# Normalised rows moved from GpSimd to VectorE, router sums re-ordered, one expert block fewer

## What was changed

The rows of the second batch and the normal rows are computed by VectorE. The weights of a token's four choices are found by matching expert numbers instead of slot numbers, so this match no longer needs the slot sums; it and the sums move to other units and to places behind the masks of the scores. Two filler matmuls of TensorE at the start go. The last pair has one block (63 in all).

```diff
+    blocks_of = lambda r: range(1 if r == PAIRS - 1 and BLOCKS_MAX % 2 else 2)
...
 # GpSimd
-            def second_rows(tiles):
-                for t in tiles:
-                    pool.tensor_scalar(xr[1][:, t - TB, :], accB[:, t, :], mv[:, t, 0:1], rstd[:, 1, t:t + 1],
-                                       ALU.subtract, ALU.mult).then_inc(rows_of_b1, 1)
...
-            def normal_rows(n):
-                if n in XN_UNITS:
-                    p = XN_UNITS.index(n)
-                    for t in (2 * p, 2 * p + 1):
-                        pool.tensor_scalar(accA[:, t, :], accB[:, t, :], mv[:, t, 0:1], rstd[:, 0, t:t + 1],
-                                           ALU.subtract, ALU.mult).then_inc(normal, 1)
...
-            def choice(n):
-                if n == RANKS + 1:
+            def name_choice(n):
+                if n == LOGITS + 1:
+                    pool.wait_ge(masked, 1)
+                    pool.tensor_tensor(route[:, 1, :, 0:E], route[:, 2, :, 0:E],
+                                       order_t[:, :].unsqueeze(1).to_broadcast([P, NT, E]), ALU.mult).then_inc(named, 1)
+            def weigh_choice(n):
+                if n == RANKS:
                     pool.wait_ge(chosen_done, 1)
                     pool.tensor_tensor(match, match, route[:, 0, :, 0:E].unsqueeze(2).to_broadcast([P, NT, TOPK, E]),
                                        ALU.mult).then_inc(weighed, 1)
...
                 for job in first_jobs:
                     weights(job, it)
+                weigh_choice(n)
                 if n >= 0:
                     q_sin(n, it)
...
                         first_powers(1)
                         q_sin(n, it)
-                        second_rows(range(TB, TB + 2))
                         q_lo(n, it)
-                        second_rows(range(TB + 2, NT))
                     weights(job, it)
...
-                normal_rows(n)
 # TensorE
             last.then_inc(cx_mm, 1)
-            keep_busy(2)
...
-                    pe.wait_ge(normal, 2 * v + 2)
+                    pe.wait_ge(ln_step, LN["xn", 2 * v + 1])
...
-                    for j in range(2):
+                    for j in blocks_of(r):
 # VectorE
+            def rms_rows(b):
+                ve.wait_ge(ln_pow, b + 1)
+                for t in tiles_of(b):
+                    did(ve.tensor_scalar(xr[b][:, t - b * TB, :], accB[:, t, :], mv[:, t, 0:1], rstd[:, 1, t:t + 1],
+                                         ALU.subtract, ALU.mult), "xr", t)
+            def normal_rows(n):
+                if n in XN_UNITS:
+                    p = XN_UNITS.index(n)
+                    ve.wait_ge(ln_pow, B + 1)
+                    for t in (2 * p, 2 * p + 1):
+                        did(ve.tensor_scalar(accA[:, t, :], accB[:, t, :], mv[:, t, 0:1], rstd[:, 0, t:t + 1],
+                                             ALU.subtract, ALU.mult), "xn", t)
...
                         rope_sum(q, it)
                         k_lo(k, it)
+                        rms_rows(1)
...
                     guests(n, 4)
+                    route_m(n)
                     for ch in chs[:2]:
                         chunk(ch, it)
                     z_part(n, it)
                     route_1(n)
-                    route_2(n)
...
                 for ch in k_last:
                     k_lo(ch, it)
+                normal_rows(n)
                 z_part(n, it)
...
             def route_0(n):
                 if n == LOGITS + 1:
+                    for t in range(NT):
+                        last = ve.max(top8[:, t, :], route[:, 1, t, 0:E])
+                    then(last)
+                    then(ve.memset(top8[:, :, TOPK:8], -BIG))
                     match_out(range(0, 4))
+                if n == RANKS:
+                    ve.wait_ge(named, 1)
+                    for t in range(NT):
+                        last = ve.max(topE[:, t, :], biased[:, t, :])
+                    then(last)
+                    ve.tensor_tensor(match, biased.unsqueeze(2).to_broadcast([P, NT, TOPK, E]),
+                                     topE[:, :, 0:TOPK].unsqueeze(3).to_broadcast([P, NT, TOPK, E]),
+                                     ALU.is_equal).then_inc(chosen_done, 1)
                 if n == RANKS + 1:
+                    for s in (4, 8, 16):
+                        shift_add(s)
...
+            def route_m(n):
+                if n == RANKS:
                     ve.wait_ge(weighed, 1)
...
             def route_3(n):
...
-                if n == LOGITS:
-                    for t in range(NT):
-                        last = ve.max(top8[:, t, :], route[:, 1, t, 0:E])
...
-                if n == RANKS:
-                    for s in (4, 8, 16):
-                        shift_add(s)
-                if n == RANKS + 1:
-                    ve.tensor_tensor(match, dest.unsqueeze(2).to_broadcast([P, NT, TOPK, E]), ...
```

More of the change, by code:

```diff
@@ L86, in attention_pair_moe_kernel @@
     ROW = D + 1 + 2 * TOPK
+    blocks_of = lambda r: range(1 if r == PAIRS - 1 and BLOCKS_MAX % 2 else 2)
+    USED = [sum(1 for r in range(SHARED, PAIRS) if j in blocks_of(r)) for j in range(2)]
     DENSE, MOE = HALF + 9, HALF + 13
@@ L193, in attention_pair_moe_kernel @@
         for key in ([("stats", t) for t in tiles] + [("mean_var", t) for t in tiles] +
-                    [(what, b) for what in ("var", "eps")] + [("xr", t) for t in tiles if b == 0]):
+                    [(what, b) for what in ("var", "eps")] + [("xr", t) for t in tiles]):
             LN[key] = len(LN) + 1
+    for t in range(NT):
+        LN["xn", t] = len(LN) + 1
     for b in range(B):
@@ L261, in attention_pair_moe_kernel @@
         bn_t = sb("block_numbers", 1)
+        order_t = sb("expert_numbers", E)
+        topE_t = sb("experts_top", NT * 8)
         cws_t = sb("slot_weights", 8)
@@ L358, in attention_pair_moe_kernel @@
         route = rt_t[:, :].rearrange("p (w t e) -> p w t e", w=3, t=NT)
+        topE = topE_t[:, :].rearrange("p (t e) -> p t e", t=NT)
         top8 = small_t[:, 0:NT * 8].rearrange("p (t e) -> p t e", t=NT)
@@ L375, in attention_pair_moe_kernel @@
         bias_added, table_in = sem("bias_added"), sem("table_loaded")
-        rows_of_b1, normal = sem("second_rows"), sem("normal_rows")
         cx_mm, cx_ev = sem("const_turned"), sem("const_kept")
@@ L393, in attention_pair_moe_kernel @@
         matched = sem("slots_matched")
-        ones_done, chosen_done, weighed = sem("ones_ready"), sem("choice_matched"), sem("choice_weighed")
+        ones_done, named, chosen_done, weighed = (
+            sem(n) for n in ("ones_ready", "choice_named", "choice_matched", "choice_weighed"))
         rt_exp, idx_done, rows_done, et_done = sem("router_exp"), sem("dest_ready"), sem("rows_ready"), sem("blocks_ready")
@@ L566, in _ @@
                 for j in range(2):
-                    sp.wait_ge(y_out[j], 16 * (PAIRS - SHARED))
+                    sp.wait_ge(y_out[j], 16 * USED[j])
                     sp.dma_start(macc[j][:, b * TB:(b + 1) * TB, :],
@@ L634, in _ @@
             pool.iota(bn_t[:, :], [[0, 1]], base=0, channel_multiplier=1,
+                      allow_small_or_imprecise_dtypes=True).then_inc(consts, 1)
+            pool.iota(order_t[:, :], [[1, E]], base=1, channel_multiplier=0,
                       allow_small_or_imprecise_dtypes=True).then_inc(consts, 1)
@@ L747, in scatter_y @@
                 p = r - SHARED
+                if j not in blocks_of(r):
+                    return
                 if j == 0:
@@ L800, in step @@
                         q_sin(n, it)
-                        second_rows(range(TB, TB + 2))
                         q_lo(n, it)
-                        second_rows(range(TB + 2, NT))
                     weights(job, it)
-                choice(n)
+                name_choice(n)
                 if n == -1:
@@ L810, in step @@
                     normal_power()
-                normal_rows(n)
                 if n in (GS + 1, 2 * GS + 1):
                     pool.wait_ge(bc_in, 32)
-                    pool.wait_ge(normal, NT)
+                    pool.wait_ge(ln_step, LN["xn", NT - 1])
                     half = NT // 2
@@ L855, in turn_xr @@
                     for t in range(TB):
[L856 to L859, removed]
+                        pe.wait_ge(ln_step, LN["xr", b * TB + t])
                         m = pe.transpose((bS if b == 0 else (bank["ob"], bank["zb"]))[k][:, t * P:(t + 1) * P],
@@ L952, in guest @@
                     else:
-                        pe.wait_ge(wr_in[(r - SHARED) % 3], 96 * ((r - SHARED) // 3 + 1))
+                        pe.wait_ge(wr_in[(r - SHARED) % 3], 96 * ((r - SHARED) // 3) + 48 * len(blocks_of(r)))
                         kept(pe, ("X", r))
@@ L967, in guest @@
                                                   xbT[:, r % 2, k, j * P:(j + 1) * P], start=w == 0 and j == 0 and k == 0,
-                                                  stop=w == 1 and j == 1 and k == KD - 1, skip_group_check=True)
```

(57 more changed lines are left out.)

## The computation

```python
xn = _layernorm(x)                          # x: 2 x 512 x 256
x  = x + attn(xn) + ffn(xn)
# attn: 16 heads of 128, causal softmax, biases, W_O
# ffn:
x1 = rmsnorm(xn, ln1_w); q, k, v = x1 @ wq, x1 @ wk, x1 @ wv      # 16 query heads, 4 key heads, rotary
h  = xn + causal_attention(q, k, v) @ wo
xf = rmsnorm(h, ln2_w)
probs = softmax(xf @ gate_w.T)              # 32 experts
sel = top_k(probs + bias_e, 4)
rw  = probs[sel] / max(sum(probs[sel]), 1e-12)
ffn = h + sum over the chosen e of rw_e * (silu(xf @ weg[e]) * (xf @ weu[e])) @ wed[e] \
        + (silu(xf @ wsg) * (xf @ wsu)) @ wsd
```

## The kernel as it stood

| | before |
|---|---|
| median of 3 runs | 797.4 us (795.85 to 797.7) |
| the profiled execution | 794.62 us, span 792.8 us |
| granted TensorE clock, mean | 0.986 |
| PE busy | 750.2 us, 95% |
| DVE busy | 539.9 us, 68% |
| ACT busy | 489.9 us, 62% |
| POOL busy | 494.1 us, 62% |
| multiplication of the choice by POOL (L728) | 2.3 us, once |

### Profiler output for the unedited kernel

One profiled execution on the slowest core, in us unless ns is written; L12 is line 12 of the kernel. 1 busy time (PEld: TensorE's weight loads), 2 busy tenths in 40 slices (PEclk: granted clock), 3 DMA queues, 4 the chain that ended last, 5 costly groups with the idle time before them and its releaser, 6 DMA issues.

```text
span 792.8 us, 14431 instructions
## 1 busy us (share of the span) xinstructions
PE 750.2 (95%) x4657; PEld 668.6 (84%) x4657; DVE 539.9 (68%) x1667; ACT 489.9 (62%) x1219; POOL 494.1 (62%) x564
## 2 busy tenths in 40 slices
PE   7759779999999999999998899999999999999997
PEld 4649669889888989888977788999999999999996
DVE  5647567979788797766678876665555565555564
ACT  3646557778777776667443566566556665566652
POOL 6957667867786778434433677366555865656553
PEclk9988999999999999999999999999999999999999
DMA  6000000000010129900100254077786777667634
GB/s 189 8 14 14 21 8 27 14 20 23 14 41 28 40 67 327 280 15 14 41 14 27 76 177 143 30 167 180 177 219 146 190 176 178 145 149 170 143 56 143
DMA packets 103523, 77.51 MB, mean 98 GB/s; under 512 B 6982, under 2 KB 102298, under 8 KB 103450
## 3 DMA queue, kind: packets, MB, share of 16 engines
q1 hardware_dynamic: 92114, 63.13, 27.7%
q0 software_dynamic: 10752, 12.74, 9.6%
q10 hardware_dynamic: 584, 0.73, 0.3%
HBM read 51.75 MB, written 24.82 MB: 97 GB/s over the span
## 4 chain that ended last, share of the span: by engine, by line
PE 76%; DVE 9%; ACT 6%; POOL 6%; issue 2%; DMA 1%; ACTq 0%; DVEq 0%; POOLq 0%
PE j L870 19%; PE ob L870 11%; PE zb L870 10%; PE s L870 10%; PE t L1011 7%; PE j L965 4%; ACT probs L1186 3%; PE j L973 2%; DVE probsT L1461 2%; PE zb L965 2%; PE ob L965 2%; POOL probs L700 1%; PE s L996 1%; POOL acc_a L621 1%; DVE probs L1446 1%
## 5 line engine op out<-in xcount | busy, mean ns | idle before, releaser
L700 POOL TENSOR_SCALAR probs<-probs,inv_sum 128x128 f32<-128x128 f32 x240 | 141.2, 600 | 152.8 <-DVE inv_sum L1452 148.1
L1186 ACT ACTIVATE probs<-probs,neg_max 128x128 f32<-128x128 f32 (+3 forms) x256 | 143.1, 559 | 126.9 <-DVE neg_max L1446 125.3
L1446 DVE CUSTOM_DVE_ANT_0 probs<-s,mask 128x128 f32<-128x128 f32 (+3 forms) x256 | 120.1, 485 | 40.4 <-PE s L996 27.4
L870 PE MATMUL s<-k_heads,q_heads 128*128 128x256 f32 (+2 forms) x576 | 140.6, 366 | 7.4 <-DVE neg_max L1446 7.0
L753 POOL DMA_INDIRECT moe_sum_dram<-late,slot_tokens x64 | 100.7, 1574 | 39.4 <-ACT late L1274 28.3
L1461 DVE TENSOR_TENSOR probsT<-t,probsT 128x384 fp32r<-128x384 f32 (+2 forms) x192 | 101.2, 548 | 11.1 <-ACT probsT L1201 11.0
L870 PEld LDWEIGHTS s<-k_heads,q_heads 128*128 128x128 f32 x576 | 93.2, 194 | 13.8 <-DVE neg_max L1446 10.0
L1201 ACT ACTIVATE probsT<-t 128x384 fp32r<-128x384 f32 (+2 forms) x192 | 90.1, 488 | 18.1 <-PE t L1011 17.8
L1011 PE MATMUL t<-ident,probs 128*128 128x128 f32 x640 | 94.7, 275 | 3.4 <-POOL probs L700 2.8
L1011 PEld LDWEIGHTS t<-ident,probs 128*128 128x128 f32 x640 | 74.8, 141 | 12.5 <-POOL probs L700 4.7
L870 PE MATMUL zb<-probsT,v_heads 128*128 128x512 f32 (+2 forms) x351 | 68.9, 340 | 1.4 <-DVE probsT L1461 0.9
(11 more groups left out here) (256 smaller groups left out, 1600.1 us busy)
## 6 DMA issues: line engine op xcount, KB each, us to landing
x_slots_dram<-mask SPq DMA_DIRECT2D x1, 8480.0 KB, 37.7
late<-x_slots_dram SPq DMA_DIRECT2D x32, 265.0 KB, 4.7
late<-in_L_ffn_weg_dram SPq DMA_DIRECT2D x64, 128.0 KB
late<-in_L_ffn_weu_dram SPq DMA_DIRECT2D x64, 128.0 KB
late<-in_L_ffn_wed_dram SPq DMA_DIRECT2D x64, 128.0 KB
moe_sum_dram<-mask SPq DMA_DIRECT2D x2, 1152.0 KB, 7.0
raw_qk<-in_L_ffn_wq_dram SPq DMA_DIRECT2D x16, 128.0 KB, 2.2
raw_o<-in_L_ffn_wo_dram SPq DMA_DIRECT2D x8, 256.0 KB, 2.7
```

The costliest lines, as they stand in the source:

```text
L700: pool.tensor_scalar(piece, piece, rinv[:, u % 2, i:i + 1], 1.0, ALU.mult, ALU.mult).then_inc(p_norm, 1)
L870: m = pe.matmul(dst, lhs(a), rhs(b), start=first and i == 0, stop=last_ and i == 2, skip_group_check=skip)
L1186: act.activation(piece, piece, ACT.Exp, bias=nmax[:, u % 2, i:i + 1], scale=-1.0, accum_out=rsum[:, u % 2, i:i + 1]).then_inc(e_done, 1)
L1446: ve.tensor_tensor_reduce(pr[:, u % 2, P_OFF[i]:P_OFF[i] + width], bS[i % 2][:, 0:width], mask_t[:, S - width:S], INV_SCALE, BIG, ALU.add, ...
```

## Expected

The prediction took TensorE, 95% busy over most of its span, as the bound, with only its waits to win: 11 + 3.5 + 3 + 0.7 = 18 us, so 797.4 - 18 = 779 us, range 771 to 788.

## On the chip

Faster: a run takes 3.0% less time than it did.

| | before | after |
|---|---|---|
| median | 796.62 us (795.01 to 797.7, 4 runs) | 773.16 us (771.24 to 773.67, 4 runs) |
| ratio | | 0.9703, 95% interval 0.9677 to 0.9728: faster |
| the profiled execution | 794.62 us, span 792.8 us | 773.67 us, span 771.8 us |
| granted TensorE clock, mean | 0.986 | 0.99 |
| PE, DVE, ACT, POOL busy | 750.2, 539.9, 489.9, 494.1 us | 745.4, 547.1, 488.8, 478.1 us |

A forecast was written before the change was run, and what follows sets the result against it.

The forecast's parts named there:

- the normal rows: First 140 us: TensorE's 14.8 us of acc_a waits almost vanish with these rows on VectorE; 11 us counted as won.
- the second batch's rows: At the start: 5.4 us of GpSimd rows leave the chain before q_heads, partly hidden before; 3.5 us won.
- routing: Routing units: TensorE waits up to 4.0 us for VectorE's scores; spreading sums and match behind the masks wins about 3 us.
- the last block: Last pair: the 64th block's matmuls and scatter go, about 0.7 us won.
- limit those heads next: Units of the normal rows: VectorE gets 1.4 us more; rope and softmax chains limit next, so 11 of 14.8 us.
- the way to the other side: VectorE's rows, matches and sums delay the scores' masks more than the waits saved, lower starting clock: 801 us; slower 0.04.
- The two filler matmuls taken out at the start: TensorE at the start: removing two idle fills, part of 1.91 us, counted as nothing, since a lower clock may eat it.

## Review

### Why the prediction was right, and which of its terms were not

The prediction was 779 us, 771 to 788; measured were 773.16 us against 796.62 us. Direction and range held. Its sum of 18 us was 11 for the normal rows, 3.5 for the second batch's rows, 3 for routing and 0.7 for the last block; the traces give 18.4, -1.2 (the whole start), 3.6 and 1.5 us; the other heads lost 1.3 us. That the total stayed in the range is in part luck: 7.4 us too little for the normal rows stood against 4.7 us too much for the start.

**Main cause.** TensorE waited 14.8 us, in four heads, for normal rows that GpSimd made last in its step, behind a rotary subtraction and its weight preparation. After the change these waits are 2.5 us. With only these rows put back on GpSimd at the old place the kernel took 788.88 us instead of 773.16 us. With the rows on GpSimd but ahead of the subtraction and the weights it took 774.04 us; and the kernel before with that one move, all else unchanged, took 781.16 us, against 795.53 us beside it. So it was the place in the order of work, not the engine, that won most of the 23.5 us.

**The normal rows, 11 us predicted, 18.4 us won: mechanism right, size too small.** Two steps failed. The prediction expected VectorE, with 1.4 us more to do, to limit those heads next; its rows cost it 1.4 to 1.9 us a pair, yet TensorE's remaining wait is 2.5 us in all. And it counted the idle time alone. The four heads held 12.3 us less waiting, but TensorE was also busy 6.0 us less in them for the same matmuls (37.6 us, against 43.6 us with the rows put back at the old place): behind most of these waits, 3 to 4.5 us long, the clock was down. In the kernel before, the granted clock was 1.00 from 37 to 41 us, TensorE idled 3.93 us for the rows, and the next 3 us ran at 0.50, the 1.2 GHz level (first the turn of the rows with the idle before it, then two windows: us, PE busy, clock, DMA share, GB/s):

```profile
43.67 1.12 PE L901 MATMUL ob<-ident,acc_a 128*128 128x128 f32 x4 [3.93 <-POOL acc_a L621]
```

```profile
37.00:41.00 4.00, 2.75 (x19) 1.00 0.00 0
43.67:46.67 3.00, 3.00 (x9) 0.50 0.01 3
```

Behind the waits of 3.09 and 4.51 us it was 0.50 too; behind the one of 3.27 us it stayed at 1.00. With the rows put back it was 0.50 to 0.54 behind all four. After the change it is 1.00 from 45 to 110 us, the 2.4 GHz level. When TensorE was kept occupied through the late rows, the projection matmuls of these heads went from a mean of 550 to 408 ns; that run's total of 788.48 us shows no gain; its fillers outlasted the waits by 5.6 us. So the clock's effect on the matmuls is shown, its worth of about 6 us in the time is an estimate.

The Trainium skill's page "TensorE: Matmul & The Clock Gate", section "What's actually happening", says that "the default state is throttled, and activity releases the throttle". The trace agrees in these heads, 0.50 behind three of the four waits and 1.00 where the waits are gone.

**The second batch's rows, 3.5 us predicted, nothing won in the kernel as changed: this step failed.** The prediction's sum took the 5.4 us of GpSimd rows off the chain and left out what stands behind them on VectorE (it named delayed masks only as the way to the other side). There the four rows took 3.64 us right ahead of the first scores' mask. TensorE's wait for the first queries, which GpSimd finishes behind those rows, fell from 2.6 to 1.0 us, and a wait of 1.9 us for the masks came. With these rows alone put back on GpSimd the first head ended at 38.31 us instead of 38.33 us, and the kernel took 772.12 us. Both kernels lack the two filler matmuls of the start. With them put back the first head ended at 35.98 us, against 37.10 us in the kernel before, so there the move may be worth up to 1.1 us; no run separates it.

**The two filler matmuls taken out at the start, counted as nothing: a loss.** The prediction named the clock and let it cancel against the time of the fillers. They had cost no time: with them back, the first products start at 12.95 instead of 12.94 us and six of them take 1.63 instead of 3.31 us. The first head ends 2.35 us earlier. The kernel took 770.82 us then; by the intervals this is not separated from 773.16 us.

**Routing, 3 us predicted, 3.6 us won.** A head's time here is from the end of the one before to its own. The 4.0 us wait of TensorE for the masks, where the slot sums, the match and GpSimd's multiplication met, has become 0.2 us, and head 40 fell from 17.46 to 11.66 us. The clock has a part here too: TensorE was busy 12.58 us in this head before and 10.97 us after, so 1.6 of the 5.8 us is matmul time behind the wait. The wait and the clock behind it before, and the wait of this head after:

```profile
439.06 2.19 PE L870 MATMUL s<-k_heads,q_heads 128*128 128x384 f32 x6 [3.99 <-DVE neg_max L1446]
```

```profile
440.00:444.00 4.00, 4.00 (x12) 0.62 0.03 4
```

```profile
PE s L868 <- DVE neg_max L1458: 0.2, 1, 0.2
```

The units that took the work over gave some back (head 39 went from 11.54 to 12.27 us, with a wait of 1.7 us for VectorE's keys). Head 36 was 1.65 us longer in the profiled execution, at a low clock; with the normal rows put back at the old place it was not, and heads 36 to 41 took 76.6 us there, 5.2 us less than before. So the term is nearer 5 us where the clock does not fall. Why the clock fell in head 36 in three of the eight profiles is open.

**The last block, 0.7 us predicted, 1.5 us won**, in the two heads that hold the last pair (27.03 to 25.49 us). The prediction gave the block's matmuls and scatter as about 0.7 us, and no row for it. TensorE had no idle time in these two heads before or after, at a granted clock of 1.00 in both, so the 1.5 us is the time of the block's matmuls alone, over twice the term.

The strongest way to the other side, masks delayed by VectorE's new work, did occur, 1.9 us at the start, and did not spread to the units of the normal rows.

### What to carry to other kernels

When an engine waits for a small guest job of another engine, look first at where that job stands in the other's order; moving one call here won 14.4 us with no faster engine. Price such a wait with the clock behind it: in the four heads that held them, 12.3 us less waiting was worth 18.4 us. And before work is handed to an idle engine, look at the next instruction behind it there: 3.64 us of rows ahead of a mask took back what the other engine gained.

### What the runs showed of the hardware that was not expected

In the kernel before, a part of the 4.0 us routing wait was VectorE's copy of 32 columns, held up beside GpSimd. VectorE and GpSimd there:

```profile
436.42 0.15 DVE L1831 TENSOR_SCALAR block_expert<-block_expert 128x1 f32<-128x1 f32 x1
436.49 1.98 DVE L1832 COPY late<-router_small 128x32 f32<-128x32 f32 x1
438.50 0.17 DVE L1833 COPY late<-slot_numbers 128x8 f32<-128x8 f32 x1
```

```profile
436.09 2.34 POOL L728 TENSOR_TENSOR late<-late,router 128x1024 f32<-128x1024 f32 x1 [4.38 <-DVE late L1826]
```

And the same copy in the kernel after, with GpSimd idle:

```profile
418.82 0.18 DVE L1827 COPY late<-router_small 128x32 f32<-128x32 f32 x1
```

The copy took 1.98 us while GpSimd multiplied, and ended within 0.05 us of it; alone it took 0.18 us. The operation on one column ahead of it, in the same 2.34 us, took 0.15 us and was not held. The normal rows on VectorE spread too, from 405 to 1180 ns for one form, but GpSimd was busy beside the short ones as well as the long ones. No run here took its work away from beside them, so for the rows the cause is not shown.

The Trainium skill's page "SBUF — State Buffer", section "SBUF: two separate sides", says that GpSimd and a VectorE operation in a 2-port mode take one shared port pair in turn, and that the later one waits for the whole instruction. The copy agrees with it: 1.98 us beside GpSimd, 0.18 us alone. That it ran in such a mode no run here shows.
